# Token embedding, gated linear attention and a 4-bit feed-forward layer on eight cores: P first, its mean by TensorE, two folds ahead of the embeddings, loads that wait for no gather, and other sequences on all engines

## The chip, the cores and the metric

The kernel runs on the 8 cores of one Trainium2 chip. The work is split by tokens, every core runs the same program on its own 256 tokens with its own copy of the weights, and the cores don't speak to each other. The metric is the device time in microseconds of the slowest core, as the median of several runs.

## What is computed

A batch of 16 sequences of 128 token ids goes through one layer. The reference, cut to what matters:

```python
h = einsum('bse,me->bsm', E[token_ids], P)          # E 32000 x 128, P 512 x 128
h = h + attn(layernorm(h), w_in, w_out)
h = h + ffn(layernorm(h), gate_W, gate_s, up_W, up_s, down_W, down_s)

def attn(x, w_in, w_out):                            # 16 heads of 32
    q, k, v, a, g = split(x @ w_in.T, 5)             # w_in 2560 x 512
    q = q * rsqrt(mean(q * q over a head) + eps)
    u = tanh(k) * v
    a = clip(sigmoid(a + 2), 0.6, 0.9995)
    mem = scan along the sequence: mem = a * mem + u     # in chunks of 64
    y = sigmoid(g) * (q * mem) + (1 - sigmoid(g)) * v
    return y @ w_out.T

def ffn(x, ...):                                     # weights of 4 bits, scales per 32
    return (gelu(x @ Wg.T) * (x @ Wu.T)) @ Wd.T      # 512 -> 4096 -> 512
```

Ids of 32000 and more read the last row of E.

## The kernel before

Each core has two token tiles (t = 0, 1) of 128 tokens. The attention weights are never multiplied with the normed h as such. With pc = P minus its mean over the 512 model columns, x @ w_in.T equals (embedding scaled by 1/std of its h) @ (pc.T @ w_in.T). So the kernel makes ten products `fold(i)` of pc with a piece of w_in (512 KB each, 128 x 1024 f32), four f32 matmuls of 128x256 apiece; ScalarE copies the result from one of two PSUM banks into `wc` (`copy_wc`), and `make_piece(i)` multiplies it with the scaled, turned embeddings `embs_t`. The order of the pieces is q of unit 0 and 1, then a, k, v of unit 0, a, k, v of unit 1, then the gates; a unit is half of the model columns. P, pc, w_in and the embeddings lie in the buffer called `early`, which later holds feed-forward weights.

At the start the last row of E is spread over all rows of `emb` by TensorE and copied there by VectorE, the ids (1 KB) are loaded and turned into row numbers, and GpSimd issues two indirect gathers, one for each tile, which write only the rows of valid ids. P (256 KB) is turned by TensorE into `pt_sb`; its mean over the rows is made of a sum on VectorE (`p_sum`) and one product with a constant matrix `mean`; VectorE then subtracts it. The embeddings are turned (`turn_emb`), copied, multiplied with P (`make_h`), and VectorE and ScalarE make mean and standard deviation of h (`first_stats`, `first_std`); VectorE scales the embeddings (`scale_emb`), and TensorE turns them again (`turn_embs`).

Beside this, the scales of the feed-forward weights are loaded (`all_scales`, 128x1536 f32), their maximum is taken by VectorE and GpSimd (`gmax`), `scale_factors` and `undo_factors` make powers of two of it, ScalarE and VectorE split the scales into a high and a low f16 part, GpSimd stores both to DRAM (`scale_parts`, 768 KB), and after that loads them back for each of 8 groups, spread over partitions, into `scl`. The packed weights of a group (384 KB) are unpacked into 8-bit codes on VectorE (`unpack_shift`, `unpack_join`), converted to f16 by ScalarE (`convert(g, m)`, m being gate, up or down) and multiplied with the two scale parts by VectorE (`scale_high`, `scale_low`).

After the attention's scans TensorE adds `project(u, t)` (two f32 products each) to the sum that `open_sum(t)` has opened with h itself; `second_stats(t)` and what follows norm it, `turn_x2`, `x2_high` and `x2_low` make an f16 pair of it. The gate and up products of the first two steps are made for tile 0 while tile 1 is still on its way: 24 matmuls for each step and matrix, eight of them with `x2_high`, then four that also need `x2_low(0)`, and so twice. Then TensorE goes through 16 steps of gate, up and, two steps later, down products.

The order of the work is written by hand. Every engine runs its own list; semaphores set by name are what makes one wait for another, and a waiting instruction holds back all that stands behind it on its engine. SP issues all plain loads in one queue, and there it stopped twice: `load_w_in(1)` waited for the row numbers, and the scales with all loads behind them for `pool_zero`, which GpSimd sets when it has issued both gathers.

The lines of the profile that the text speaks of: L222 loads of w_in, L255 loads of `scl`, L262 gathers, L277 the store of the scale parts, L468 `turn_emb`, L472 `make_h`, L478 `open_sum`, L490 `fold`, L498 and L505 `make_piece` and the last piece, L530 `project`, L551 gate and up, L576 down, L714 `scale_high`, L719 `scale_low`, L850 `second_stats`, L865 `x2_low`, L872 the first instruction of a feed-forward step on VectorE.

Of the kernel before, what the change touches and what calls it, by code (L numbers as in the profile page):

```python
# [60 lines left out]
WARM_FIRST, WARM_P = 6, 2  # L61
# [31 lines left out]
def lm_layer(nc, ids, table, p_rows, w_in, w_out, all_scales, packed, scale_parts, out):  # L93
    with ExitStack() as ctx:
# [39 lines left out]
        def unit_buffer(i):  # L134
# [14 lines left out]
        p_sum = sb("p_sum", [P, P], F32)  # L149
# [22 lines left out]
        last_in, last_spread, emb_ready = sem("last_in"), sem("last_spread"), sem("emb_ready")  # L172
# [8 lines left out]
        p_summed, p_turned, pt_copied, mean_made, pc_ready = (  # L181
            sem("p_summed"), sem("p_turned"), sem("pt_copied"), sem("mean_made"), sem("pc_ready"))
# [37 lines left out]
        def _(sp):  # L220
# [7 lines left out]

            sp.dma_start(ids_sb[:, :], ids).then_inc(ids_in, 16)
            sp.dma_start(flat(p_sb), p_rows).then_inc(p_in, 16)  # L230
            load_w_in(0)

            sp.wait_ge(rows_ready, 1)
            load_w_in(1)
            sp.wait_ge(pool_zero, 1)
            sp.dma_start(flat(scales_sb), all_scales).then_inc(scales_in, 16)
            load_w_in(2)
            load_packed(0)
            load_w_in(3)
            load_packed(1)  # L240
            for j in range(4, N_PIECES):
                load_w_in(j)
            sp.dma_start(flat(w_out_sb), w_out).then_inc(w_out_in, 16)
            for g in range(2, GROUPS):
                load_packed(g)
# [6 lines left out]
        def _(pool):  # L252
# [6 lines left out]
            pool.wait_ge(emb_ready, 1)  # L259
# [27 lines left out]
        def _(act):  # L287
# [102 lines left out]
            nc.scalar.dma_start(last_row[:, :], table[VOCAB - 1:VOCAB, :]).then_inc(last_in, 16)  # L390
            act.wait_ge(zeros_ready, 1)
# [5 lines left out]
            copy_emb(1)  # L397
            first_std(0)
            first_std(1)
            copy_wc(1)  # L400
            copy_embs(0)
            copy_embs(1)
            square(0)
            copy_wc(2)
            square(1)
            act.wait_ge(s_up_ready, 1)
            act.wait_ge(scales_in, 16)
            for m in range(MATS):
                nc.scalar.activation(parts_sb[:, 0, m, :], scales_sb[:, m, :], ACT.Copy, scale=s_up[:, m:m + 1])\
                    .then_inc(scales_scaled, 1)  # L410
            copy_wc(3)
            query(0)
            act.wait_ge(sum_made, UNITS)
            nc.scalar.activation(flat(rms[:, :, :]), ps[:, SUM_BANK, 0:UNITS * SUMS], ACT.Sqrt, bias=bias[:, 2:3],
                                 scale=1.0 / HEAD_DIM).then_inc(rms_ready, 1)
            query(1)
            copy_wc(4)
            nc.scalar.activation(warm[:, 1:2], bias[:, 0:1], ACT.Sigmoid)
            decay(0)
            rates(0)  # L420
            copy_wc(5)
            key(0)
            value(0)
            convert(0, 0)
            copy_wc(6)
            decay(1)
            rates(1)
            copy_wc(7)
            key(1)
            value(1)  # L430
            copy_wc(8)
            copy_wc(9)
            nc.scalar.activation(sg[:, 0, :], piece(0, G), ACT.Sigmoid).then_inc(g_sig, 1)
            for t in range(TT):
                last_gate(t)
            convert(0, 1)
            nc.scalar.activation(warm[:, 2:3], bias[:, 0:1], ACT.Sqrt)
            second_std(0)
            second_norm(0)
            x2_high(0)  # L440
            convert(0, 2)
            convert(1, 0)
            second_std(1)
            second_norm(1)
            x2_high(1)
            nc.scalar.activation(warm[:, 3:4], bias[:, 0:1], ACT.Gelu_apprx_tanh)
            for t in range(TT):
                copy_h(t)
            for s in range(STEPS):
                g = s // 2 + 1  # L450
                ffn_gelu(s)
                if s % 2 == 0 and g < GROUPS:
                    convert(g, 1)
# [7 lines left out]
        def _(pe):  # L461
# [582 lines left out]
```

## Time and profile before

| what | us |
|---|---|
| median of 3 runs | 184.69 (184.63 to 184.77) |
| the profiled execution | 184.6 |
| its span on the slowest core, core 1 | 182.8 |
| spans of the 8 cores | 180.3 to 182.8 |
| TensorE busy in that span | 173.9 (95%) |
| VectorE busy | 134.2 (73%) |
| ScalarE busy | 89.6 (49%) |
| bytes moved on a core | 18.32 MB |

All rows of the profile are those of core 1 unless the text says otherwise. Times count from the start of the core's span. The chain of work goes back from the last instruction to what released it each time, so its pieces add up to the span. A wait is named by what came last. The time to landing of a DMA counts from its issue to its semaphore. An f32 matmul is recorded as two.

### The profile page before, as it was taken

What the parts mean: (1) busy time and instruction counts of PE and PEld (TensorE: products, weight loads), DVE (VectorE), ACT (ScalarE), POOL (GpSimd) and SP (SyncE); (2) the same over time, 40 slices, a digit from 0 to 9 for tenths busy, and PEclk for the clock granted to TensorE, in tenths of its full rate; (3) what the DMA queues carried; (4) which work ended last, traced back from release to release, by engine and by line L of the source; (5) the groups of instructions that cost most, each with busy time, mean ns of one, the idle gap of its engine ahead of it and who ended that gap; (6) DMA issues with size and microseconds to landing.
All of it is one profiled execution on the core that took longest, in us unless ns stands there. A gap on an engine that the chain in (4) does not pass through costs nothing.

```text
span 182.8 us, 3230 instructions; the slowest of 8 cores (180.3 to 182.8 us)
## 1 busy us (share of the span) xinstructions
PE 173.9 (95%) x1354; PEld 138.8 (76%) x1354; DVE 134.2 (73%) x204; ACT 89.6 (49%) x110; POOL 10.1 (5%) x19
## 2 busy tenths in 40 slices
PE   6859999999898999999999999999999999999994
PEld 3527898885268997878878787787878878787762
DVE  5307988699797999999999779597787953703113
ACT  3112559738386965738717715654561574111200
POOL 2500120020000100101001001000100000000000
PEclk9987999999999999999999999999999999999999
DMA  3789999969000333702705400600600000000003
GB/s 60 231 245 292 311 335 342 329 192 214 13 5 0 98 78 90 172 0 86 174 4 161 99 0 13 162 0 0 159 17 0 4 0 0 0 4 0 0 4 115
DMA packets 4976, 18.32 MB, mean 100 GB/s; under 512 B 707, under 2 KB 992, under 8 KB 4834
## 3 DMA queue, kind: packets, MB, share of 16 engines
q1 hardware_dynamic: 3600, 11.01, 19.1%
q0 software_dynamic: 1360, 7.11, 15.6%
q8 instruction: 11, 0.18, 0.4%
q14 instruction: 3, 0.02, 0.0%
q10 hardware_dynamic: 2, 0.00, 0.0%
HBM read 16.91 MB, written 1.31 MB: 100 GB/s over the span
## 4 chain that ended last, share of the span: by engine, by line
PE 88%; DVE 5%; DMA 3%; issue 1%; POOL 1%; ACT 0%; POOLq 0%; DVEq 0%
PE ps L551 45%; PE ps L576 23%; PE ps L490 9%; PE ps L498 4%; DMA early<-table,rows 3%; PE ps L530 2%; PE ps L472 2%; DVE w L714 1%; DVE w L719 1%; PE ps L478 1%; PE ps L514 1%; DVE stats L850 1%; POOL early L262 1%; PE ps L505 0%; PE ps L523 0%
## 5 line engine op out<-in xcount | busy, mean ns | idle before, releaser
L551 PE MATMUL ps<-x2T,w 128*128 128x256 f16 (+1 forms) x480 | 43.5, 251 | 0.6 <-DVE w L719 0.6
L551 PE MATMUL ps<-x2T,early 128*128 128x256 f16 x384 | 43.2, 273 | 0.0
L551 PEld LDWEIGHTS ps<-x2T,w 128*128 128x128 f16 x480 | 39.0, 98 | 4.6 <-DVE w L719 0.8
L551 PEld LDWEIGHTS ps<-x2T,early 128*128 128x128 f16 x384 | 37.6, 98 | 4.4
L872 DVE SCALAR_TENSOR_TENSOR region<-region,undo,ps 128x512 f32<-128x512 f32 x16 | 11.9, 743 | 24.3 <-PE ps L551 24.3
L388 ACT ACTIVATE region<-region 128x512 f16<-128x512 f32 x16 | 10.1, 631 | 33.8 <-DVE region L872 33.8
L299 ACT ACTIVATE early<-codes 128x2048 f16<-128x2048 fp8e4 x12 | 22.7, 1895 | 0.0
L299 ACT ACTIVATE w<-codes 128x2048 f16<-128x2048 fp8e4 x12 | 22.7, 1901 | 0.0
L576 PE MATMUL ps<-w,region 128*128 128x256 f16 (+1 forms) x144 | 22.1, 308 | 0.0
L576 PE MATMUL ps<-early,region 128*128 128x256 f16 (+1 forms) x144 | 21.8, 308 | 0.0
L381 ACT ACTIVATE region<-ps,undo 128x512 f32<-128x512 f32 x16 | 10.9, 681 | 22.1 <-PE ps L551 22.1
L490 PE MATMUL ps<-early 128*128 128x256 f32 x80 | 19.2, 388 | 0.3 <-DVE early L906 0.3
L576 PEld LDWEIGHTS ps<-w,region 128*128 128x128 f16 x144 | 14.1, 98 | 6.7
L576 PEld LDWEIGHTS ps<-early,region 128*128 128x128 f16 x144 | 14.1, 98 | 6.8
L490 PEld LDWEIGHTS ps<-early 128*128 128x128 f32 x80 | 15.3, 196 | 3.8 <-issue 1.0
L714 DVE TENSOR_TENSOR w<-w,scl 128x2048 f16<-128x2048 f16 x12 | 14.6, 1218 | 0.1
L714 DVE TENSOR_TENSOR early<-early,scl 128x2048 f16<-128x2048 f16 x12 | 14.6, 1216 | 0.0
L719 DVE TENSOR_TENSOR early<-early,scl 128x2048 f16<-128x2048 f16 x12 | 14.6, 1215 | 0.0
L719 DVE TENSOR_TENSOR w<-w,scl 128x2048 f16<-128x2048 f16 x12 | 14.6, 1215 | 0.0
L878 DVE TENSOR_TENSOR region<-region 128x512 f16<-128x512 f32 x16 | 10.9, 683 | 1.4 <-ACT region L388 1.4
L255 POOL DMA_DIRECT2D scl<-scale_parts x8 | 4.1, 519 | 97.4 <-DVE w L719 64.4
L498 PE MATMUL ps<-embs_t,wc 128*128 128x256 f32 x36 | 8.8, 381 | 0.0
(120 smaller groups left out, 141.7 us busy)
## 6 DMA issues: line engine op xcount, KB each, us to landing
scl<-scale_parts POOLq DMA_DIRECT2D x8, 768.0 KB, 5.9
early<-w_in SPq DMA_DIRECT2D x10, 512.0 KB, 12.7
packed_sb<-packed SPq DMA_DIRECT2D x8, 384.0 KB, 9.8
w_out_sb<-w_out SPq DMA_DIRECT2D x1, 1024.0 KB, 20.6
w<-all_scales SPq DMA_DIRECT2D x1, 768.0 KB, 7.0
scale_parts<-w POOLq DMA_DIRECT2D x1, 768.0 KB, 10.0
early<-p_rows SPq DMA_DIRECT2D x1, 256.0 KB, 4.2
out<-h SPq DMA_DIRECT2D x1, 256.0 KB, 2.1
```

Source lines behind the costliest of these rows:

```text
L255: nc.gpsimd.dma_start(scl[:, g % 2].rearrange("p s m w -> p (s m w)"), src)\
L299: nc.scalar.activation(slots[g % SLOTS][:, 1, m], src, ACT.Copy, scale=CODE_UNIT)\
L381: nc.scalar.activation(th[:, s % 2, :], ps[:, GATE_BANK + 2 * (s % 2), :], ACT.Gelu_apprx_tanh, scale=undo[:, 0:1]).then_inc(gelu_done, 1)
L388: nc.scalar.activation(inter[:, s % INTER_SLOTS, 0, :], th[:, s % 2, :], ACT.Copy).then_inc(inter_hi, 1)
L490: last = nc.tensor.matmul(ps[:, FOLD_BANK + i % 2, 0:UCP], pc[:, kt, :], w_in_sb[:, i, kt, :], start=(kt == 0), stop=(kt == KT - 1))
L498: last = nc.tensor.matmul(dst, wc[:, i % WC_SLOTS, c * P:(c + 1) * P], embs_t[:, :].rearrange("p (t s) -> p t s", t=TT), start=True, stop= ...
L551: last = nc.tensor.matmul(ps[:, GATE_BANK + 2 * b + m, i * TOK + first:i * TOK + first + count], w[:, ws, m, kt // 2, at:at + P], x2T[:, x ...
L576: last = nc.tensor.matmul(ps[:, bank, 0:count], inter[:, b, xs, at:at + P], w[:, ws, 2, i, col:col + count], start=(s == 0 and i == 0 and ...
L714: V_.tensor_tensor(by_half(slots[g % SLOTS][:, 0, m]), by_half(slots[g % SLOTS][:, 1, m]), scl[:, g % 2, 0, m, :].unsqueeze(1).broadcast_t ...
L719: V_.tensor_tensor(low, low, scl[:, g % 2, 1, m, :].unsqueeze(1).broadcast_to([P, 4, GW]), ALU.mult)\
L872: V_.scalar_tensor_tensor(th[:, b, :], th[:, b, :], undo[:, 1:2], ps[:, GATE_BANK + 2 * b + 1, :], ALU.mult, ALU.mult).then_inc(inter_read ...
L878: V_.tensor_tensor(inter[:, i, 1, :], th[:, s % 2, :], inter[:, i, 0, :], ALU.subtract)\
```

## The change

P is loaded ahead of the ids. Its mean is no longer a sum on VectorE and one product: TensorE multiplies each of the four blocks of P with the constant matrix and adds them up in PSUM, ahead of the turning of P. The two idle products between them (`keep_warm(WARM_P)`) are gone.

```diff
+            pe.wait_ge(p_in, 16)
+            for kt in range(KT):
+                last = nc.tensor.matmul(ps[:, MEAN_BANK, 0:P], mean[:, :], p_sb[:, kt, :], start=(kt == 0),
+                                        stop=(kt == KT - 1))
+            last.then_inc(mean_made, 1)
             pe.wait_ge(ident_ready, 1)
-            pe.wait_ge(p_in, 16)
             for kt in range(KT):
                 last = nc.tensor.transpose(ps[:, PT_BANK, kt * P:(kt + 1) * P], p_sb[:, kt, :], ident[:, :])
             last.then_inc(p_turned, 1)
-            pe.wait_ge(p_summed, 1)
-            nc.tensor.matmul(ps[:, MEAN_BANK, 0:P], mean[:, :], p_sum[:, :], start=True, stop=True)\
-                .then_inc(mean_made, 1)
-            keep_warm(WARM_P)
             pe.wait_ge(pc_ready, 1)
             fold(0)
+            fold(1)
             turn_emb(0)
             pe.wait_ge(pt_copied, 1)
             turn_emb(1)
             make_h(0)
             make_h(1)
-            fold(1)
+            fold(2)
+            fold(3)
             turn_embs(0)
             turn_embs(1)
-            fold(2)
+            fold(4)
             pe.wait_ge(embs_copied, TT)
             make_piece(0)
             make_piece(1)
-            fold(3)
...
-            for t in range(TT):
-                open_sum(t)
+            open_sum(0)
             pe.wait_ge(w_out_in, 16)
             pe.wait_ge(y_ready, 1)
             project(0, 0)
             pe.wait_ge(y_ready, 2)
             project(1, 0).then_inc(attn_made, 1)
+            open_sum(1)
             project(0, 1)
             turn_x2(0)
```

GpSimd no longer waits for `emb_ready` by name (the row numbers come behind that copy on VectorE). From the second group on, `unpack_shift` waits ahead of its third instruction until the codes of the group before are joined.

SP's queue before, from its start; `early` is P or w_in, `w` here is the buffer of the scales:

```order
L229 DMA ids_sb<-ids 128x2
L230 DMA early<-p_rows 128x512
L222 DMA early<-w_in 128x1024 x2
L236 DMA w<-all_scales 128x1536
L222 DMA early<-w_in 128x1024
L227 DMA packed_sb<-packed 128x3072
L222 DMA early<-w_in 128x1024
L227 DMA packed_sb<-packed 128x3072
L222 DMA early<-w_in 128x1024 x6
L243 DMA w_out_sb<-w_out 128x2048
```

And now:

```order
L228 DMA early<-p_rows 128x512
L229 DMA ids_sb<-ids 128x2
L221 DMA early<-w_in 128x1024 x2
L232 DMA w<-all_scales 128x1536
L221 DMA early<-w_in 128x1024 x2
L226 DMA packed_sb<-packed 128x3072
L221 DMA early<-w_in 128x1024
L226 DMA packed_sb<-packed 128x3072
L221 DMA early<-w_in 128x1024 x4
L242 DMA w_out_sb<-w_out 128x2048
L221 DMA early<-w_in 128x1024
```

P went ahead of the ids, the pieces 2 and 3 of w_in both ahead of the first packed group, and w_out ahead of the last piece. The waits at the second piece and at the scales are gone.

TensorE before, from the turning of P to the first pieces (`early` is P, w_in or the embeddings):

```order
L597 MATMUL ps<-ident,early 128x128 x4
L600 MATMUL ps<-p_sum,mean 128x128
L464 MATMUL ps<-zeros 128x512 x2
L490 MATMUL ps<-early 128x256 x4
L468 MATMUL ps<-ident,early 128x128 x2
L472 MATMUL ps<-early,emb_t 128x512 x2
L490 MATMUL ps<-early 128x256 x4
L482 MATMUL ps<-ident,early 128x128 x2
L490 MATMUL ps<-early 128x256 x4
L498 MATMUL ps<-embs_t,wc 128x2x128 x4
```

And now:

```order
L605 MATMUL ps<-early,mean 128x128 x4
L610 MATMUL ps<-ident,early 128x128 x4
L499 MATMUL ps<-early 128x256 x8
L477 MATMUL ps<-ident,early 128x128 x2
L481 MATMUL ps<-early,emb_t 128x512 x2
L499 MATMUL ps<-early 128x256 x8
L491 MATMUL ps<-ident,early 128x128 x2
L499 MATMUL ps<-early 128x256 x4
L507 MATMUL ps<-embs_t,wc 128x2x128 x4
```

Two folds stand ahead of the embeddings instead of one, two behind h instead of one, and the fifth ahead of the first pieces, where it was the third.

VectorE before, from the last scan's end to the first statistics of tile 1:

```order
L813 SCALAR_TENSOR_TENSOR region<-region 128x256
L820 SCALAR_TENSOR_TENSOR region<-region 128x256
L850 BN_STATS stats<-ps 128x6
L854 BN_AGGR mv<-stats 128x2
L826 TENSOR_TENSOR region<-region 128x256
L859 RECIPROCAL rstd<-rstd 128x1
L860 SCALAR_TENSOR_TENSOR shift<-mv,rstd 128x1
L832 TENSOR_TENSOR region<-region 128x256
L837 TENSOR_TENSOR region<-region 128x256
L714 TENSOR_TENSOR w<-w,scl 128x2048
L719 TENSOR_TENSOR w<-w,scl 128x2048
L865 TENSOR_TENSOR x2T<-ps,x2T 128x4x128
```

And now, with L725 and L730 for `scale_high` and `scale_low`, L840 for `query_memory` (L820 before), L870 for the statistics and L885 for `x2_low`; the first row stands ahead of the second tile's last scan:

```order
L725 TENSOR_TENSOR w<-w,scl 128x2048
L828 SCALAR_TENSOR_TENSOR region<-region 128x256
L833 SCALAR_TENSOR_TENSOR region<-region 128x256
L870 BN_STATS stats<-ps 128x6
L874 BN_AGGR mv<-stats 128x2
L840 SCALAR_TENSOR_TENSOR region<-region 128x256
...
L857 TENSOR_TENSOR region<-region 128x256
L730 TENSOR_TENSOR w<-w,scl 128x2048
L725 TENSOR_TENSOR w<-w,scl 128x2048
L730 TENSOR_TENSOR w<-w,scl 128x2048
L885 TENSOR_TENSOR x2T<-ps,x2T 128x4x128
```

The first `scale_high` moved ahead of the statistics, `query_memory` behind them, and three scalings instead of two stand between the last y and `x2_low(0)`.

The maximum of the scales, `scale_factors` and `undo_factors` moved on VectorE ahead of and between the first statistics and the scaling of the embeddings; the split of the scales on ScalarE ahead of `copy_embs`; and on ScalarE the copies of `wc`, the squares, rates, keys, values, conversions and copies of h stand in another order, with each `convert` mostly one place earlier.

## Rows read from the trace of the kernel before

**Rows 1.** The cores: span and mean granted TensorE clock.

```profile
core 1: 182.8 us, clock 0.991
...
core 6: 182.0 us, clock 1.000
```

**Rows 2.** The chain that ended last, core 1: start us, us, what.

```profile
17.48 1.73 PE ps L490 x8
...
42.62 1.72 PE ps L478 x4
44.34 3.52 PE ps L530 x8
...
47.88 0.71 DVE stats L850
...
56.38 1.51 PE ps L551 x24
```

**Rows 3.** TensorE's timeline, core 1: start us, us, engine, line, tiles, count, idle before.

```profile
7.71 1.99 PE L490 MATMUL ps<-early 128*128 128x256 f32 x8 [0.35 <-DVE early L906]
...
11.82 0.30 PE L468 MATMUL ps<-ident,early 128*128 128x128 f32 x1 [2.00 <-DMA early<-table,rows]
...
52.91 2.84 PE L551 MATMUL ps<-x2T,w 128*128 128x128 f16 x48
```

**Rows 4.** Stretches, core 1: length, busy of each engine, PEclk, DMA share, GB/s.

```profile
0.00:4.00 4.00, 2.23 (x7) 1.35 (x8) 2.18 (x14) 1.49 (x2) 1.14 (x5) 1.00 0.25 24
4.00:6.00 2.00, 2.00 (x8) 0.77 (x6) 0.89 (x3) 0.00 (x0) 1.00 (x1) 1.00 0.95 329
10.00:14.00 4.00, 2.18 (x4) 0.99 (x5) 0.53 (x1) 0.57 (x3) 0.00 (x0) 0.80 0.91 263
14.00:20.00 6.00, 6.00 (x25) 4.71 (x24) 5.07 (x13) 1.31 (x5) 0.81 (x1) 0.85 0.97 295
0.00:19.80 19.80, 15.38 (x54) 9.64 (x55) 9.55 (x29) 4.22 (x11) 4.69 (x10) 0.91 0.74 214
```

**Rows 5.** TensorE's timeline, core 5: the third fold.

```profile
15.88 1.99 PE L490 MATMUL ps<-early 128*128 128x256 f32 x8 [0.78 <-DMA early<-w_in]
```

**Rows 6.** DMAs issued from 0 to 3 us, core 1: KB each, us to landing.

```profile
early<-w_in SPq DMA_DIRECT2D x1, 512.0 KB, 5.2
early<-p_rows SPq DMA_DIRECT2D x1, 256.0 KB, 4.2
...
ids_sb<-ids SPq DMA_DIRECT2D x1, 1.0 KB, 1.7
```

**Rows 7.** GpSimd's timeline, core 1: second gather, store of the scale parts, their loads.

```profile
6.53 1.02 POOL L262 DMA_INDIRECT early<-table,rows  x1 [0.27 <-issue]
...
26.41 1.23 POOL L277 DMA_DIRECT2D scale_parts<-w  x1 [6.84 <-DVE w L743]
36.65 1.08 POOL L255 DMA_DIRECT2D scl<-scale_parts  x2 [9.02 <-DMA scale_parts<-w]
```

**Rows 8.** The gathers' line, core 1: us to landing of the two.

```profile
DMA to landing us min/median/max: 4.4/4.8/5.2
```

**Rows 9.** SP's timeline, core 1: the issue of piece 3 of w_in.

```profile
9.00 1.25 SPq L222 DMA_DIRECT2D early<-w_in  x1
```

**Rows 10.** DMAs issued from 8.6 to 10 us, core 1.

```profile
early<-w_in SPq DMA_DIRECT2D x1, 512.0 KB, 10.8
```

**Rows 11.** VectorE's timeline, core 1, ahead of and in the tail.

```profile
45.26 0.42 DVE L808 SCALAR_TENSOR_TENSOR region<-region 128x256 f32<-128x256 f32 x1
...
50.30 1.22 DVE L714 TENSOR_TENSOR w<-w,scl 128x2048 f16<-128x2048 f16 x1
...
52.57 0.68 DVE L865 TENSOR_TENSOR x2T<-ps,x2T 128x512 f16<-128x512 f32 x1
```

**Rows 12.** DMAs issued from 36.6 to 37.2 us, core 1.

```profile
scl<-scale_parts POOLq DMA_DIRECT2D x2, 768.0 KB, 9.2
```

**Rows 13.** The page's groups of instructions: busy, mean ns, idle before.

```profile
L872 DVE SCALAR_TENSOR_TENSOR region<-region,undo,ps 128x512 f32<-128x512 f32 x16 | 11.9, 743 | 24.3 <-PE ps L551 24.3
```

More of the change, by code:

```diff
@@ L60 @@
 X2_BANK, GATE_BANK = 2, 4
-WARM_FIRST, WARM_P = 6, 2
+WARM_FIRST = 6
 HEADS = P // HEAD_DIM
@@ L390, in _, with split_scales, query_rms, first_gate @@
             nc.scalar.dma_start(last_row[:, :], table[VOCAB - 1:VOCAB, :]).then_inc(last_in, 16)
+            def split_scales():
+                act.wait_ge(s_up_ready, 1)
+                act.wait_ge(scales_in, 16)
+                for m in range(MATS):
+                    nc.scalar.activation(parts_sb[:, 0, m, :], scales_sb[:, m, :], ACT.Copy, scale=s_up[:, m:m + 1])\
+                        .then_inc(scales_scaled, 1)
+            def query_rms():
+                act.wait_ge(sum_made, UNITS)
+                nc.scalar.activation(flat(rms[:, :, :]), ps[:, SUM_BANK, 0:UNITS * SUMS], ACT.Sqrt, bias=bias[:, 2:3],
+                                     scale=1.0 / HEAD_DIM).then_inc(rms_ready, 1)
+            def first_gate():
+                nc.scalar.activation(sg[:, 0, :], piece(0, G), ACT.Sigmoid).then_inc(g_sig, 1)
             act.wait_ge(zeros_ready, 1)
@@ L397, in _ @@
             copy_emb(1)
+            copy_wc(1)
             first_std(0)
+            copy_wc(2)
             first_std(1)
-            copy_wc(1)
+            split_scales()
             copy_embs(0)
+            copy_wc(3)
             copy_embs(1)
             square(0)
-            copy_wc(2)
+            query(0)
             square(1)
[L406 to L415, printed above, removed]
             query(1)
             copy_wc(4)
+            query_rms()
             nc.scalar.activation(warm[:, 1:2], bias[:, 0:1], ACT.Sigmoid)
+            rates(0)
             decay(0)
-            rates(0)
             copy_wc(5)
+            value(0)
             key(0)
-            value(0)
+            rates(1)
             convert(0, 0)
             copy_wc(6)
+            copy_wc(7)
             decay(1)
-            rates(1)
-            copy_wc(7)
             key(1)
+            copy_wc(8)
             value(1)
-            copy_wc(8)
             copy_wc(9)
-            nc.scalar.activation(sg[:, 0, :], piece(0, G), ACT.Sigmoid).then_inc(g_sig, 1)
-            for t in range(TT):
-                last_gate(t)
+            first_gate()
+            last_gate(0)
             convert(0, 1)
+            last_gate(1)
             nc.scalar.activation(warm[:, 2:3], bias[:, 0:1], ACT.Sqrt)
+            convert(0, 2)
             second_std(0)
@@ L444, in _ @@
             second_norm(1)
+            copy_h(0)
             x2_high(1)
+            convert(1, 1)
             nc.scalar.activation(warm[:, 3:4], bias[:, 0:1], ACT.Gelu_apprx_tanh)
-            for t in range(TT):
-                copy_h(t)
+            copy_h(1)
             for s in range(STEPS):
@@ L451, in _ @@
                 ffn_gelu(s)
-                if s % 2 == 0 and g < GROUPS:
+                if s % 2 == 0 and 1 < g < GROUPS:
                     convert(g, 1)
@@ L621, in _ @@
             sum_squares(1)
-            fold(4)
-            fold(5)
             pe.wait_ge(q_copied, 1)
             make_piece(3)
+            fold(5)
             pe.wait_ge(q_copied, 2)
             make_piece(4)
+            turn_rates(0)
             fold(6)
-            turn_rates(0)
             pe.wait_ge(a_sig, 1)
@@ L632, in _ @@
             fold(7)
+            fold(8)
             pe.wait_ge(k_tanh, 1)
@@ L637, in _ @@
             turn_rates(1)
-            fold(8)
             fold(9)
@@ L892, in _ @@
             dve.wait_ge(last_spread, 1)
-            V_.tensor_copy(emb, ps[:, LAST_BANK, 0:P].unsqueeze(1).broadcast_to([P, TT, P])).then_inc(emb_ready, 1)
+            own.mark(V_.tensor_copy(emb, ps[:, LAST_BANK, 0:P].unsqueeze(1).broadcast_to([P, TT, P])))
             dve.wait_ge(ids_in, 16)
@@ L902, in _ @@
             V_.memset(warm[:, 3:4], 0.0).then_inc(ident_ready, 1)
-            dve.wait_ge(p_in, 16)
-            V_.tensor_reduce(p_sum[:, :], p_sb.rearrange("p k e -> p e k"), AX_X, ALU.add).then_inc(p_summed, 1)
             dve.wait_ge(mean_made, 1)
```

67 lines of the change are left out of this document (36 added, 31 removed).

## The prediction, made before the changed kernel ran

> **What bounds the kernel now.** I read the cores first: the slowest, core 1, spans 182.8 us at a mean granted clock of 0.991, core 6 has 182.0 at 1.000 [rows 1]. The profiled execution took 184.6 us, so 1.8 us lie outside the span, and it stands 0.1 under the median of 184.69. Next the chain that ended last [rows 2]. Its second half is TensorE (PE) in the feed-forward part without a gap; nothing in the change shortens that. Ahead of it PE works densely from the third fold at 17.48 to the first projection at 44.34, finishes tile 0 of the attention sum at 47.86, and then VectorE (DVE) carries the chain from `second_stats` at 47.88 to the gate products at 56.38. So the time is set by two things: when the dense stretch starts, and how long the DVE tail is. What comes before the dense stretch is a wait: PE's timeline shows 2.00 us idle until the second gather has landed, from 9.8 to 11.8 [rows 3], and the windows show the granted clock at 0.80 and 0.85 of full in the two stretches after that idle [rows 4], so for a part of them it stood on the lower of its two levels, 1.2 instead of 2.4 GHz. On core 5 the third fold waits 0.78 us for its piece of w_in [rows 5]: loads are the second thing that binds here.
>
> **Part by part.** *P first, mean by TensorE.* Removed are the sum of P on DVE and two idle products; added are three more small f32 products. Fold 0 starts at 7.71 now [rows 3]; P lands 0.43 us earlier than its 1.17+4.2 = 5.4, but piece 0 of w_in keeps its issue at 1.64 and lands at 6.8 [rows 6]. I take 0.5 us earlier, between 0 and 0.9 (fold 0 can't be ahead of that landing). It only makes the wait for the embeddings longer, so it is worth nothing by itself.
>
> *Two folds ahead of the embeddings.* A fold costs 1.73 us (eight records of the chain [rows 2]). Folds 0 and 1 run 7.2 to 10.8. The second gather was issued at 6.53 [rows 7] and took 5.2 us [rows 8]: 11.7. The ids are now issued behind P. Alone they land 1.7 us after issue, which costs nothing; at worst they land with P, 4.9 instead of 2.4 [rows 6], and the gathers move by 2.5. P is a small load, so I take 0.9: embeddings at 12.6, with 11.7 and 14.2 as ends. Then two products for h (1.73, as long as a fold), folds 2 and 3 (3.46), and turns and copies (0.6): by this path fold 4 could start at 18.4.
>
> *No load waits any more, and the order of loads.* Fold 4 now stands ahead of all pieces, so PE needs five pieces of w_in where it needed three before its first `make_piece`. Ahead of and with piece 4 in SP's queue are P 0.26 MB, five pieces 2.62, the scales 0.79 (128 x 1536 f32 by shape) and one packed group 0.39: 4.06 MB. Bytes moved and bytes landed differ: piece 3 was issued at 9.00 and took 10.8 [rows 9, 10], so it landed at 19.8, when 214 GB/s x 19.8 us = 4.24 MB had moved [rows 4] for 3.57 MB queued up to it. I add this 0.66, so piece 4 lands when 4.72 MB have moved. 0.10 MB move in the first 4 us; after that the rate of a full queue counts: 4.62 MB at 329 GB/s (4 to 6 us) is 14.0 us, at 263 (10 to 14 us) 17.6, at 295 (14 to 20 us) 15.7 [rows 4]. That gives 18.0, 21.6 and 19.7. The best row was taken with nothing else in flight, the middle one is the longest and full; I take it with a little credit for the good start, 19.5. It is later than the 18.4 of the embeddings' path: **the loads take the place of the gathers as what PE waits for**, some 1.1 us, and late ids or the lower clock in that stretch are mostly hidden behind it.
>
> *The dense stretch.* From fold 2 to the first projection it was 44.34 - 17.48 = 26.86 us [rows 2]. From fold 4 on it lacks two folds (3.46) and one of the two `open_sum` products (half of 1.72), which moved behind project(1, 0): 22.54. At its end PE needs y of unit 0. From the second `turn_rates` PE has 4.3 us left (fold 9, piece 8, the last piece, one open sum); DVE has norm_q, key, weigh, scan, query and less at half size, then gate and add in full, 4.7 by the rows' lengths of 0.42 at half size [rows 11] and 0.7 in full. So PE waits 0.4 there (0 to 1.0). Four projections take 3.52. `second_stats(0)` starts at X + 22.54 + 0.4 + 3.52 + 0.02 = X + 26.5, X being the start of fold 4.
>
> *The tail.* Before, from stats to the gate products that waited on `scale_low(0, 1)`: 56.38 - 47.88 = 8.50. 48 of 96 products of token tile 0 were left to do then, at 2.84 us per 48 [rows 3]: 11.3 us until they are done. After, DVE does query_memory inside this path (+0.42) and one scaling earlier, ahead of stats, but `x2_low(0)` now stands behind three scalings instead of two: the tail of before reached x2_low at 52.57, 4.69 after stats, with two scalings in it (2.27 from 50.30) [rows 11]. Now it is 4.69 + 0.42 + 1.14 + its own 0.68 = 6.9. PE has done 8 of the 96 by then and needs 88 more, 5.2: 12.1. I take 0.7 **lost** here (0.4 to 1.0): the scaling that went ahead was not what PE waited for, x2_low is. Moved copies on ScalarE (ACT) cost nothing: they lie beside folds and waits. Sum: span = X + 26.5 + (182.8 - 47.88) + 0.7 = X + 162.1, time = X + 163.9. With X = 19.5: **183.4 us**, 1.3 under the median. Core 6 and core 1 differ in before by the clock mostly; afterwards all wait for the same kind of load.
>
> **Rivals.** *Loads in time (0.20).* If the rate of the first microseconds holds, X is set by the embeddings' path, 17.8 to 18.6, and the time is 181.7 to 182.5. For it: the 329 GB/s row. Against it: fourteen microseconds of lower rows.
>
> *Loads late (0.15).* At 263 GB/s or with gathers between them X is 20.3 to 21.6: 184.2 to 185.5, mostly around no change. For it: the row, and core 5's wait although only 2.62 MB stood in SP's queue up to that piece.
>
> *Late embeddings, the side that is slower (0.12).* The gathers now start into a full queue, and their ids come behind P. If they land at E, fold 4 starts at E + 5.8, and at E + 7.3 where the idle before them again lowers the clock (about 1.5 us by the windows at 0.80 over 4 and 0.85 over 6 us, 0.8 + 0.9 lost, part of it outside the path). With the clock lowered it is slower than before by more than 0.2% from E = 13.9 on; E = 14.3, one w_in load of 1.8 us more in front of the gather than I took, gives X = 21.6 and 185.5. For it: idle of about 1.8 us is left by my own sum, and 2.00 us lowered the clock on core 1. Against it: the gathers took 4.4 and 5.2 us [rows 8] with loads already in flight. The Trainium skill (DMA: Bandwidth & Descriptors, Queues, rings and completion order) says that a DMA engine takes turns between its queues by whole packets of several descriptors, so that a small gather waits out a packet of the big load; it is the reason one would give for this rival, and speaks against letting loads run ahead of the gathers. No row of before shows the gathers under a full queue.
>
> *Scale factors late (0.10).* `scale_high(0, 0)` now stands ahead of work that attention needs, and waits for the broadcast scales. Store and load took 26.41 to 36.65 and 9.2 us [rows 7, 12]. The packed group lands about 18, unpack and split put the store at 22, so the scales land near 41.5. DVE wants them at about 43.5, 2.5 us ahead of stats. If the store shares the queue badly and they come at 45, the price is 1.0 to 1.5 us: 184.4 to 184.9.
>
> **How the numbers follow.** My own case, 183.0 to 184.1, has 0.43. Fast side: own case 0.43, loads in time 0.20, and small parts of late scales (0.04) and late loads (0.03) under 184.32, the bound of 0.2%, which is about what a measurement of this kernel can tell from no change: 0.70. Within 0.2%: late loads 0.06, late scales 0.05, late embeddings 0.03: 0.14. Slower: late embeddings 0.09, late loads 0.06, late scales 0.01: 0.16. The range 181.8 to 185.2 leaves out about a third of the fast case and the ends of the slow ones, 0.15 in all.
>
> **What would show it.** Right: a PE wait on `early<-w_in` ahead of the fifth fold near 19 to 20 us; no wait on the second gather beyond 13; stats 26.5 us after that fold; the span's end 135.6 after stats; PE idle ahead of the ninth product of the first gate group, released by x2T. Wrong: fold 4 released by ACT or DVE (embeddings' path), the clock under 0.9 after 14 us, DVE idle ahead of the first scaling until `scl` lands, or waits of PE inside the feed-forward part, which I cost at nothing because DVE sat idle for 24 us there in front of PE's products [rows 13].

## The result and the profile after

The changed kernel takes **211.26 us** (median of 4, 210.34 to 218.06); the kernel before, run beside it on the same chip, 184.73 (184.63 to 208.38 in 4). The ratio is **1.144**, with a 95% interval of 1.139 to 1.149: slower, where the prediction said 1.3 us faster. The view of the cores shows where this comes from before anything else is read. It is the view of [rows 1], now of the changed kernel:

```profile
core 0: 182.2 us, clock 0.999
core 1: 182.4 us, clock 1.000
core 2: 209.5 us, clock 0.851
core 3: 209.9 us, clock 0.851
core 4: 207.6 us, clock 0.856
core 5: 207.8 us, clock 0.856
core 6: 182.0 us, clock 1.000
core 7: 182.5 us, clock 1.000
```

Four cores end at 182, as in the kernel before; four end 26 us later, with a mean granted clock of 0.85. They come in neighbouring pairs: 2 with 3, 4 with 5. In this kernel the disturbed executions are the result, so they are counted here: a pair is called fallen when its two cores end beyond 195 us (the 208.38 of the kernel before has no spans by core on record, and stands neither in a count below nor in the ratio). The page of core 3, its 40 slices of 5.2 us each:

```profile
PE   6959999999989999999999999999999999999994
...
PEclk9986888888888888888888888888888889999999
```

The clock falls in the third slice to 8 tenths, dips to 6, and comes back in the 34th, at 173 to 174 us, although TensorE (PE) stays as busy there as before. By stretches, core 4 has the fall, core 6 has not (columns: length, PE busy and products, granted clock, DMA share, GB/s):

```profile
core 4: us, PE busy (x), PEclk, DMA share, GB/s
2.00:8.00 6.00, 5.67 (x22) 1.00 0.84 209
8.00:12.00 4.00, 3.73 (x16) 1.00 0.92 300
12.00:14.00 2.00, 0.41 (x2) 0.88 1.05 290
14.00:22.00 8.00, 8.00 (x29) 0.81 1.00 340
...
30.00:170.00 140.00, 139.07 (x977) 0.81 0.25 66
```

Core 6:

```profile
14.00:22.00 8.00, 8.00 (x36) 1.00 0.99 330
...
30.00:170.00 140.00, 137.79 (x1174) 1.00 0.26 65
```

In 140 us core 4 makes 977 products and core 6 makes 1174, a ratio of 0.83. Read in slices of 0.1 us, core 4 has 0.81 in every one from 14 to 22 us, so this is no mean of two others: it is a third level of the granted clock beside 1.2 and 2.4 GHz (0.50 and 1.00); the kernel before showed only these two in its profile. Longer waits of the other engines follow from it and don't cause it: on core 3 the group of [rows 13] stands idle for 42.2 us instead of 24.3, always behind PE.

```profile
L892 DVE SCALAR_TENSOR_TENSOR region<-region,undo,ps 128x512 f32<-128x512 f32 x16 | 11.9, 747 | 42.2 <-PE ps L560 41.9
```

What the change does where the clock stays up is read from core 0, the timeline of [rows 3] (L499 is `fold`, L477 `turn_emb`, L481 `make_h`, L539 `project`, L560 gate and up):

```profile
8.17 3.72 PE L499 MATMUL ps<-early 128*128 128x256 f32 x16 [0.17 <-DVE early L924]
12.48 0.33 PE L477 MATMUL ps<-ident,early 128*128 128x128 f32 x1 [0.60 <-DMA early<-table,rows]
13.78 0.30 PE L477 MATMUL ps<-ident,early 128*128 128x128 f32 x1 [0.97 <-DMA early<-table,rows]
13.92 1.88 PE L481 MATMUL ps<-early,emb_t 128*128 128x512 f32 x4
15.64 3.62 PE L499 MATMUL ps<-early 128*128 128x256 f32 x16
19.09 0.38 PE L491 MATMUL ps<-ident,early 128*128 128x128 f32 x2
19.31 1.89 PE L499 MATMUL ps<-early 128*128 128x256 f32 x8
...
42.66 3.67 PE L539 MATMUL ps<-w_out_sb,region 128*128 128x512 f32 x8 [0.48 <-DVE region L857]
...
51.39 0.61 PE L560 MATMUL ps<-x2T,w 128*128 128x128 f16 x8
53.46 3.75 PE L560 MATMUL ps<-x2T,w 128*128 128x128 f16 x64 [1.46 <-DVE x2T L885]
```

`second_stats(0)` on that core, in VectorE's timeline, and the gathers' landing (the view of [rows 8]; the second was issued at 6.96 and took 6.7):

```profile
46.37 0.70 DVE L870 BATCH_NORM_STATS2 stats<-ps 128x6 f32<-128x512 f32 x1 [0.53 <-PE ps L539]
```

```profile
DMA to landing us min/median/max: 6.7/6.9/7.0
```

### The profile page after: what moved, and what is told of

It is laid out like the page before. It is cut to its first block, busy times and chain, and to the rows that moved or that the text cites. A ratio compares the mean times of both kernels' runs of the same rounds, so it can differ in the third digit from the quotient of the medians.

```text
span 209.9 us, 3235 instructions; the slowest of 8 cores (182.0 to 209.9 us)
## 1 busy us (share of the span) xinstructions
PE 201.6 (96%) x1358; PEld 154.8 (74%) x1358; DVE 134.2 (64%) x203; ACT 89.8 (43%) x110; POOL 9.0 (4%) x19
## 4 chain that ended last, share of the span: by engine, by line
PE 88%; DMA 5%; DVE 4%; issue 1%; POOL 1%; SPq 0%; ACT 0%; POOLq 0%; DVEq 0%
PE ps L560 46%; PE ps L585 22%; PE ps L499 8%; PE ps L507 5%; DMA early<-table,rows 4%; PE ps L539 2%; PE ps L481 2%; DMA ids_sb<-ids 1%; DVE w L730 1%; PE ps L523 1%; POOL early L261 1%; DVE w L725 1%; PE ps L514 1%; PE ps L487 1%; PE ps L532 1%
## 5 line engine op out<-in xcount | busy, mean ns | idle before, releaser
L560 PE MATMUL ps<-x2T,w 128*128 128x256 f16 (+1 forms) x480 | 51.8, 279 | 0.8 <-DVE x2T L885 0.8
L560 PEld LDWEIGHTS ps<-x2T,w 128*128 128x128 f16 x480 | 44.0, 108 | 8.2 <-DVE x2T L885 1.0
L560 PE MATMUL ps<-x2T,early 128*128 128x256 f16 x384 | 48.2, 292 | 0.0
L560 PEld LDWEIGHTS ps<-x2T,early 128*128 128x128 f16 x384 | 40.0, 104 | 6.9
L892 DVE SCALAR_TENSOR_TENSOR region<-region,undo,ps 128x512 f32<-128x512 f32 x16 | 11.9, 747 | 42.2 <-PE ps L560 41.9
L585 PE MATMUL ps<-w,region 128*128 128x256 f16 (+1 forms) x144 | 25.5, 339 | 0.0
L585 PE MATMUL ps<-early,region 128*128 128x256 f16 (+1 forms) x144 | 24.0, 329 | 0.0
L585 PEld LDWEIGHTS ps<-w,region 128*128 128x128 f16 x144 | 15.3, 106 | 8.9 <-issue 5.5
L499 PE MATMUL ps<-early 128*128 128x256 f32 x80 | 21.6, 426 | 0.1
L499 PEld LDWEIGHTS ps<-early 128*128 128x128 f32 x80 | 17.0, 217 | 3.9 <-issue 0.9
L725 DVE TENSOR_TENSOR w<-w,scl 128x2048 f16<-128x2048 f16 x12 | 14.6, 1219 | 0.0
L730 DVE TENSOR_TENSOR w<-w,scl 128x2048 f16<-128x2048 f16 x12 | 14.6, 1219 | 0.0
L725 DVE TENSOR_TENSOR early<-early,scl 128x2048 f16<-128x2048 f16 x12 | 14.6, 1219 | 0.0
L730 DVE TENSOR_TENSOR early<-early,scl 128x2048 f16<-128x2048 f16 x12 | 14.6, 1219 | 0.0
L507 PE MATMUL ps<-embs_t,wc 128*128 128x256 f32 x36 | 10.9, 442 | 0.0
```

What stands on the lines that cost most here:

```text
L499: last = nc.tensor.matmul(ps[:, FOLD_BANK + i % 2, 0:UCP], pc[:, kt, :], w_in_sb[:, i, kt, :], start=(kt == 0), stop=(kt == KT - 1))
L507: last = nc.tensor.matmul(dst, wc[:, i % WC_SLOTS, c * P:(c + 1) * P], embs_t[:, :].rearrange("p (t s) -> p t s", t=TT), start=True, stop= ...
L560: last = nc.tensor.matmul(ps[:, GATE_BANK + 2 * b + m, i * TOK + first:i * TOK + first + count], w[:, ws, m, kt // 2, at:at + P], x2T[:, x ...
L585: last = nc.tensor.matmul(ps[:, bank, 0:count], inter[:, b, xs, at:at + P], w[:, ws, 2, i, col:col + count], start=(s == 0 and i == 0 and ...
L725: V_.tensor_tensor(by_half(slots[g % SLOTS][:, 0, m]), by_half(slots[g % SLOTS][:, 1, m]), scl[:, g % 2, 0, m, :].unsqueeze(1).broadcast_t ...
L730: V_.tensor_tensor(low, low, scl[:, g % 2, 1, m, :].unsqueeze(1).broadcast_to([P, 4, GW]), ALU.mult)\
```

## The experiments

Two questions: is the fall of the clock due to the kernel, and to which part of it. The runs came in five groups, each with the kernel before beside it: A (e1 to e4) and B (e5 to e8) on one chip, C (e9 to e12) and D (e13 to e15) on a second, E (e16 to e18) on a third. Fallen pairs are counted over all executions, four pairs in each.

| run | kernel | us, median (range) | executions with a fallen pair | pairs |
|---|---|---|---|---|
| | before, in A, B, C, D, E | 184.3, 184.8, 185.7, 185.6, 185.1 | 1/7, 0/7, 2/7, 1/6, 3/7 | 10/136 |
| first | changed | 211.26 (210.34 to 218.06) | 4/4 | 7/16 |
| e1 | changed, again | 210.78 (210.47 to 211.01) | 6/6 | 17/24 |
| e2 | changed, fold 1 back | 214.36 (213.85 to 214.65) | 4/4 | 15/16 |
| e3 | changed, loads wait | 211.45 (210.67 to 212.44) | 6/6 | 13/24 |
| e4 | before, loads free | 212.62 (188.22 to 213.72) | 5/6 | 12/24 |
| e5 | before, fold 1 ahead | 211.65 (210.94 to 211.95) | 6/6 | 19/24 |
| e6 | before, gathers late | 187.68 (187.21 to 188.13) | 0/4 | 0/16 |
| e7 | e2, idle filled with zeros | 212.11 (211.26 to 212.47) | 6/6 | 12/24 |
| e8 | changed, no zero products first | 187.82 (185.88 to 210.45) | 1/5 | 2/20 |
| e9 | changed, both parts back | 188.66 (187.72 to 218.39) | 1/4 | 2/16 |
| e10 | before, zeros for fold 1 | 185.89 (185.75 to 210.42) | 1/4 | 1/16 |
| e11 | e4 with a pause | 188.77 (187.53 to 189.28) | 0/4 | 0/16 |
| e12 | changed, three zero products first | 210.07 (187.01 to 217.72) | 3/4 | 4/16 |
| e13 | changed, pause between the folds | 189.51 (189.44 to 222.49) | 1/4 | 2/16 |
| e14 | changed, third time | 210.57 (209.60 to 211.37) | 6/6 | 12/24 |
| e15 | e13 and a second pause | 190.73 (190.62 to 190.98) | 0/4 | 0/16 |
| e16 | e4 again | 188.56 (187.64 to 218.68) | 2/5 | 2/20 |
| e17 | e11 again | 189.26 (188.53 to 219.70) | 1/4 | 1/16 |
| e18 | e5 again | 211.22 (210.25 to 211.44) | 5/5 | 8/20 |

**Is it chance?** e1 and e14 are the changed kernel, with no edit.

> The changed kernel once more, unaltered. In its first four executions two or four cores, always neighbours in pairs, ran at a granted clock of 0.82 to 0.86 from about 12.5 us on and took 207 to 216 us; the other cores took 182.0 to 182.8. Theory 'start pattern' (something this kernel does in its first 12 us lowers the clock of a pair): again in nearly every execution, 208 to 218 us. Theory 'chance' (it strikes any kernel alike): in about 5 of the 8 executions seen so far of both kernels, so mixed here, and as often in the kernel before beside it.

> The changed kernel itself, a third time, as the control of the two others: 12 to 20 of 24 pairs, 210.0 to 211.6 us, if its share belongs to the kernel; fewer than 8 of 24 if the earlier share belonged to that chip or hour.

All 16 executions of the changed kernel, those of e1 and e14 on two chips, have a fallen pair, 36 of 64 pairs; of the kernel before 7 of 34 executions and 10 of 136 pairs have. It is a share, not a switch: which pair falls differs from execution to execution, but with four pairs and the slowest core as the metric one is enough. Chance and a bad chip are out.

**Which part?** e2 puts the second fold back behind `make_h`, e3 puts SP's two waits back, e4 takes them out of the kernel before.

```diff
 e2                          e3
-            fold(1)         +            sp.wait_ge(rows_ready, 1)
             turn_emb(0)     +            sp.wait_ge(pool_zero, 1)
 ...
+            fold(1)
```

> The changed kernel with the second fold put back behind the two products for h; loads as changed. Theory 'TensorE' (two folds back to back with the mean's products ahead of them, no gap from 2.9 to 12 us, lower the clock): no or rare lowered clock, cores at 183.0 to 184.2 span (one fold later, in part covered). Theory 'loads' (the full load queue beside the folds lowers it): still 207 to 218. Theory 'chance': as the kernel before on the same chip.

> The changed kernel with SP's two waits back at the second piece of w_in and at the scales. Theory 'loads': the lowered clock is gone or rare, cores at 182 to 184 span, since pieces 3 and 4 then land 2 us later. Theory 'TensorE': still 207 to 218. Theory 'chance': as the kernel before.

> The kernel before with SP's two waits taken out and nothing else. Theory 'loads': 207 to 218 in most executions. Theory 'TensorE': as the kernel before, 184 to 186, the gathers landing 1 to 2 us later and TensorE idle for it. Theory 'chance': as the kernel before.

None of the single theories held: with either half undone pairs fall, and the loads alone brought it into the kernel before on this chip. But they seem to be two falls. In e3, as in the changed kernel, the cores of the profiled execution fell between 12 and 14 us; in e2 and e4 between 23 and 27. One pair fits neither: in e14, the changed kernel again, it fell at 19. Of the kernel before, and of e8, e9, e10, e12, e13, e16 and e17, no fallen execution was profiled, so when their pairs fell is not known. Core 3 of e4, by stretches:

```profile
8.00:12.00 4.00, 2.35 (x9) 1.00 0.93 303
12.00:14.00 2.00, 0.97 (x4) 1.00 1.04 328
14.00:22.00 8.00, 7.98 (x36) 1.00 1.00 327
22.00:24.00 2.00, 2.00 (x14) 0.95 0.95 324
24.00:30.00 6.00, 6.00 (x28) 0.81 1.03 329
```

**The first fall.** e5 is the kernel before with one line moved, e10 puts zeros where e5 has the fold.

```diff
 e5                          e10
             fold(0)                      fold(0)
+            fold(1)         +            keep_warm(8)
             turn_emb(0)                  turn_emb(0)
 ...
-            fold(1)
```

> The kernel before with one line moved: the second fold of P ahead of the first turn of the embeddings. Loads and gathers stay as they were, so TensorE goes from its first zero product through two folds with no gap of over 1 us until about 12 us. Theory 'unbroken run' (products without a gap from 2.9 to about 12 us bring the 0.81 level): most executions have a pair of cores at 0.81 from 12 to 14 us on, over 10 of 24 pairs, about 210 us. Theory 'it takes the loads too' (0.81 needs the loads and the products together): as the kernel before, at most 2 of 24 pairs and 184.0 to 185.0 us. Theory 'chance': 1 of 28 pairs again. Cores that keep their clock should end within 0.5 us of those of the kernel before, 181.5 to 183.

> The kernel before with eight products of zeros (128x512) between the first fold and the first turn of the embeddings, where e5_before_fold1 had the second fold: about as long (1.9 us), but of zeros. Theory 'busy is busy': the unbroken run of TensorE is what counts, whatever it multiplies, so over 10 of 24 pairs fall at 12 to 14 us, about 211 us. Theory 'real operands': products of zeros don't bring the fall, at most 2 of 24 pairs, 184.5 to 186.0 us (up to 0.9 us of the turn moved behind the zeros).

These two runs are the closest to each other. Core 2 of both, first e5, then e10: TensorE's timeline (L490 `fold`, L464 zero products), and under it the stretches (columns as above):

```profile
7.72 4.18 PE L490 MATMUL ps<-early 128*128 128x256 f32 x16
...
12.37 2.25 PE L472 MATMUL ps<-early,emb_t 128*128 128x512 f32 x4 [0.26 <-ACT emb_t L309]
```

```profile
8.00:12.00 4.00, 4.00 (x18) 1.00 0.83 258
12.00:14.00 2.00, 1.74 (x6) 0.91 0.88 274
14.00:22.00 8.00, 6.50 (x25) 0.81 0.97 306
```

```profile
7.72 2.52 PE L490 MATMUL ps<-early 128*128 128x256 f32 x8
10.08 1.89 PE L464 MATMUL ps<-zeros 128*128 128x512 f16 x8
11.81 0.38 PE L468 MATMUL ps<-ident,early 128*128 128x128 f32 x2
```

```profile
8.00:12.00 4.00, 4.00 (x18) 1.00 0.91 256
12.00:14.00 2.00, 1.74 (x6) 1.00 0.98 269
14.00:22.00 8.00, 7.98 (x39) 1.00 1.00 306
```

PE is busy for the whole of 8 to 12 us in both, loads and gathers wait as before in both. With the f32 products of the second fold in the second half of it 19 of 24 pairs fall, with zeros 1 of 16. So it isn't enough that TensorE is busy: it counts what it multiplies there. The zero products are also f16 and 512 columns wide where the fold is f32 and 256 wide, so whether the zeros do it or the number format is not told apart. The Trainium skill (TensorE: Matmul & The Clock Gate, Part 1: The HAM clock gate) states a peak-current limit that takes a die to 13/16 of the clock, 0.8125, once three of its cores run dense matmuls, and that operands of zeros don't trip it. The level (0.81) agrees with the rows, and the zeros do as far as e10 goes; that a whole die falls does not, here it is pairs; that it holds while the load lasts does not either, since it ended at 173 with the same work going on.

e5 and e10 ran on different chips. On that of e10 the changed kernel fell too (e14, 12 of 24 pairs), and the kernel before beside e10 had 4 of 28. e18 repeats e5 on a third chip.

> The kernel before with the second fold ahead of the first turn, as in e5_before_fold1. Theory 'the kernel does it': over 12 of 24 pairs, 211 to 212 us. Theory 'that chip did it': at most 4 of 24 pairs.

All 5 executions fell again, though 8 of 20 pairs only. Together with e1, e3, e14 and the first result: wherever the second fold stands ahead of the turns behind six zero products, with no added pause between the folds, at least one pair fell in 33 of 33 executions. e8 and e12 take zero products from the start.

```diff
-WARM_FIRST = 6
+WARM_FIRST = 0      (e12: 3)
```

> The changed kernel without its six zero products at the start, so TensorE begins with the sum for the mean of P at about 5 us in place of 2.9 us and the unbroken run up to 12 us is 2 us shorter. Theory 'unbroken run from the start': the run is too short by 12 us, so fewer pairs fall there, at most 6 of 24, and if none does the time is 184.0 to 185.5 us, since the zero products lie beside loads. Theory 'dense products of the folds': the folds are what counts, so the pairs fall as before, 12 to 20 of 24, at 12 to 15 us, and the time stays at 210.5 to 211.5 us. A side effect either way: the mean and the first fold run at the lower clock (0.5) for longer, up to 1.5 us, with the gathers at 13.8 us as cover.

> The changed kernel with three zero products at the start in place of six (none in e8_no_first_warm). Theory 'rate of the folds': in e8_no_first_warm both folds ran at the lower rate (5.6 to 5.7 us for the sixteen products in place of 3.7) and 2 of 20 pairs fell; with three zero products TensorE reaches its full rate before or in the folds, so their products take 3.7 to 4.5 us and the pairs fall again, over 10 of 24, about 211 us, at 12 to 14 us. Theory 'zero products count' (fewer of them, fewer falls, whatever the folds' rate): 3 to 10 of 24 pairs.

On most cores PE now stands idle for about 1 us ahead of the first fold, and on 9 of the 16 cores of the two profiles the two folds take 5.4 to 6.3 us instead of 3.7. That is the length that products have at the lower of the two usual levels: eight of them took 3.78 us in e13 at a granted clock of 0.50. But the granted clock of e8's core 0 reads 1.00 in these stretches, so the lower rate is read from the products and not from the clock. Core 0 of e8:

```profile
7.69 6.08 PE L499 MATMUL ps<-early 128*128 128x256 f32 x16 [1.02 <-DMA early<-w_in]
```

2 of 20 and 4 of 16 pairs fall, in 1 of 5 and 3 of 4 executions; the kernel before had 4 of 28 pairs beside e12. With the same products at the lower rate on many cores it comes more seldom; the earlier zero products are fewer too, so the two aren't told apart. It doesn't make a better kernel: e8 without a fallen pair is 1.010 of before (1.004 to 1.016), as cores at the lower level later end at 184 to 186 us.

e13 lets the second fold wait for the third piece of w_in, e15 adds a wait ahead of the fifth.

```diff
             fold(0)
+            pe.wait_ge(w_in_in[2], 16)
             fold(1)
 ...
+            pe.wait_ge(embs_copied, TT)      (e15 alone)
             fold(4)
```

> The changed kernel with one wait added: the second fold waits for the third piece of w_in, so that TensorE pauses for 1 to 2 us at about 10 us, under the cover of the gathers (13.8 us). Theory 'unbroken full-rate products bring the fall at 12 to 14 us': with the pause none falls there. If that was the only way, at most 3 of 24 pairs and 184.0 to 186.0 us; if the early loads bring the second kind of fall in its place, 8 to 16 of 24 pairs from 23 to 26 us on and about 212 us. Theory 'the pause doesn't matter': pairs fall at 12 to 14 us as in the changed kernel, 12 to 20 of 24.

> The kernel with the pause between the first two folds, and one more: the fifth fold waits for the copies of the turned embeddings, some 0.7 us of idle time at 19 us. Theory 'a pause breaks the dense stretch' (as in e11_free_gap, 0 of 16 pairs): at most 3 of 24 pairs, 184.7 to 186.7 us. Theory 'loads': it does as e13_pause does.

2 of 16 and 0 of 16 pairs, beside 12 of 24 without a pause in the same group. But the pause was 2.5 to 4.5 us, not the 1 to 2 that I expected, and on core 7, as on four others, the fold behind it ran at the lower level (granted clock 0.50):

```profile
8.10 1.99 PE L499 MATMUL ps<-early 128*128 128x256 f32 x8 [0.34 <-DVE early L925]
14.41 3.78 PE L499 MATMUL ps<-early 128*128 128x256 f32 x8 [4.32 <-DMA early<-w_in]
```

So whether a pause at full rate would do stays open. Neither makes a better kernel than the one before: without a fallen pair they take 1.023 (1.012 to 1.033) and 1.030 (1.022 to 1.038) of it.

**The second fall.** e6 delays the gathers of the kernel before by one wait, and with them the loads that wait for the gathers; e7 fills e2's idle time with zero products; e11 moves one wait in e4 so that PE pauses at 17 to 18 us.

```diff
 e6 (GpSimd, ahead of the gathers)         e11
+            pool.wait_ge(w_in_in[0], 16)  +            pe.wait_ge(embs_copied, TT)
 e7 (behind fold(0); 3 more later)                      fold(2)
+            keep_warm(7)                  -            pe.wait_ge(embs_copied, TT)
```

> The kernel before with one wait added: GpSimd issues no gather before the first piece of w_in has landed (about 10.4 us), so that the gathers land some 4 us later and TensorE stands still longer between the first fold and the first turn. Nothing else is changed. Theory 'long idle, then dense' (a gap of 3 us and more ahead of the dense stretch is what brings the 0.81 level in the kernels with one fold ahead): over 8 of 24 pairs at 0.81, from 10 us after the dense stretch starts, about 212 us. Theory 'loads': the loads still wait for the gathers and the queues are emptier than before, so at most 2 of 24 pairs, and the time is the kernel before plus the delay of the gathers, 187.5 to 189.5 us.

> The kernel with the second fold back behind make_h, and TensorE's idle time ahead of the two turns of the embeddings filled with zero products (7 and 3 of 512 columns, about 1.5 and 0.7 us at full clock). Theory 'a busy start of any kind': filling takes the idle away, so it behaves as the changed kernel does: 0.81 from 12 to 14 us on instead of from 24 on, 12 to 20 of 24 pairs, about 211 us. Theory 'idle alone': without the gap the pairs keep their clock, at most 3 of 24, and the time is 184.0 to 186.0 us. Theory 'loads too early': no difference to the run without the filler, 15 of 16 pairs and onset at 24 to 26 us.

> The kernel before with the loads of w_in free of the gathers, as in e4_before_free, and one wait of TensorE moved one fold forward: the third fold waits for the copies of the turned embeddings, some 0.4 to 0.8 us of idle time at 15 to 17 us, where the kernel before has its wait for w_in. Theory 'missing pause': the pause breaks the dense stretch that ran from 13 us to the fall at 23.5, so at most 3 of 24 pairs fall and the time is 185.5 to 188 us. Theory 'loads themselves' (the traffic of the early loads, or the late gathers): the pause changes nothing, 8 to 16 of 24 pairs as before, about 212 us.

The idle time alone is not it: core 3 of e6 has PE busy for 2.32 of the 4 us from 8 to 12, core 3 of e4 for 2.35, and e6 has 0 of 16 pairs. (What differs is the traffic: 46 GB/s there in e6, 303 in e4.) It is at 1.015 of before, the price of late gathers. Filling it doesn't help either: e7 has 12 of 24, and on the pair of its profile the fall is at 23.1 and 23.3 us, just ahead of e2's 23.8 to 26.1. The pause of e11 went with 0 of 16, which looked like the cause. The control took that back:

> The kernel before with the loads of w_in free of the gathers, as in e4_before_free. Theory 'the kernel does it': 8 to 16 of 24 pairs, about 212 us. Theory 'that chip did it': at most 3 of 24 and 186 to 189 us.

> The same with the third fold behind the copies of the turned embeddings, as in e11_free_gap, on the same chip now as the run without that pause. Theory 'the pause keeps the clock': at most 2 of 24 pairs, 187.5 to 189.5 us. Theory 'chip': as many pairs as e16_free_again.

On the third chip the free loads without a pause brought 2 of 20 pairs, with it 1 of 16, and the kernel before had 4 of 28 there. So the second fall goes with the early loads on the first chip (39 of 64 pairs in e2, e4 and e7, 1 of 56 of before in both groups) and is not told from before on the third. Its cause is open. e9 undoes both parts of the changed kernel:

> The changed kernel with both large parts undone: the second fold behind make_h, and the loads of w_in behind the gathers. What is left of the change is P first, its mean by TensorE and the other sequences. Theory 'either half': a second fold at full rate before 12 us or loads that don't wait each bring the 0.81 level, and with neither no pair falls, at most 2 of 24, 183.5 to 185.5 us. Theory 'something else in the change' (P first, the mean by TensorE, the tail): pairs fall still, over 8 of 24, about 211 us. The cores that keep their clock tell what the rest of the change is worth: 181.0 to 183.0 us in the median, the kernel before 181.8.

2 of 16 pairs, no more than before beside it (4 of 28): P first, its mean by TensorE and the tail don't bring the fall by themselves. Its undisturbed cores end at 184.7 in the median, 2.7 later than those of before (182.0), which I had not expected; core 4 shows what with:

```profile
14.85 3.72 PE L501 MATMUL ps<-early 128*128 128x256 f32 x16 [0.35 <-DMA early<-w_in]
...
19.82 1.99 PE L501 MATMUL ps<-early 128*128 128x256 f32 x8 [1.03 <-DMA early<-w_in]
```

The changed order wants five pieces of w_in ahead of the first `make_piece`; with waiting loads they are late.

## Why the prediction was wrong

**The missing step** is the one that decided. Under "two folds ahead of the embeddings" the second fold was costed by its length alone, as filling for idle time that only helps. The sum held the granted clock at the levels seen before, and no rival had it lower for long; the list of what would show it wrong has "the clock under 0.9 after 14 us", without a price. The runs put 0.81 for some 160 us in its place, +25.6 us on core 4 against core 6, and e5 and e18 show that this one moved line is enough for it. The range of 181.8 to 185.2 had no room for it, since all its cases were about who waits for whom before 20 us.

**Two folds ahead, and the embeddings.** I had them at 12.6 with 14.2 as end. On core 0 the second gather took 6.7 us and its turn started at 13.78. The rival "late embeddings" (0.12) was the right mechanism in that: gathers under a full queue took 6.7 to 7.0 us there instead of 4.4 to 5.2 [rows 8]. Its start of fold 4, E + 5.8, came out as E + 5.5: 19.31.

**Loads take the gathers' place.** Wrong as mechanism, right in number. X was 19.5 predicted, 19.31 measured, but no wait on w_in stands ahead of the fifth fold; `turn_embs` runs straight into it. The queue was faster than the 295 GB/s row near which I put X: 298, 344 and 328 GB/s on core 0 in 8 to 12, 12 to 14 and 14 to 20 us, the last column of its stretches (length, busy of each engine, granted clock and DMA share ahead of it).

```profile
8.00:12.00 4.00, 3.72 (x17) 2.96 (x16) 0.11 (x1) 0.98 (x2) 0.44 (x2) 1.00 0.96 298
12.00:14.00 2.00, 0.55 (x3) 0.39 (x4) 1.75 (x1) 0.28 (x1) 0.00 (x0) 1.00 1.03 344
14.00:20.00 6.00, 6.00 (x27) 4.50 (x27) 4.71 (x20) 3.28 (x9) 0.37 (x1) 1.00 0.99 328
```

**The dense stretch.** Predicted X + 26.5, measured 46.37 - 19.31 = 27.06. The wait for y was 0.48 (0.4 predicted), the four projections and the step to stats 3.71 instead of 3.54, and the rest 22.87 instead of 22.54: the term is 0.3 too small.

**The tail.** Predicted 135.6 from stats to the end, measured 182.2 - 46.37 = 135.8. (The loss in the tail was taken as 0.7, though its own lines, 12.1 against 11.3, give 0.8.) PE waits 1.46 us ahead of the ninth product of the first gate group, released by x2T, as said. Scale factors were not late.

**Span.** X + 162.1 was right to 0.8 (19.31 + 162.9 = 182.2). Yet even where the clock stays up the gain is not there: such cores end at 182.4 to 182.8 in the median of e1 and e14, those of the kernel before at 181.8 to 182.0. The step that failed is in the base: "core 6 and core 1 differ in before by the clock mostly; afterwards all wait for the same kind of load". The sum started from core 1, which had its third fold at 17.48 because it had been at the lower level. On other cores of before it starts earlier: core 0 spans 181.3 with it at 15.78.

```profile
15.78 1.99 PE L490 MATMUL ps<-early 128*128 128x256 f32 x8 [0.34 <-DMA early<-w_in]
```

15.78 + 26.86, my own length of that stretch, is 42.64. On that core the first projection and `second_stats(0)` of before stand at

```profile
42.74 5.38 PE L530 MATMUL ps<-w_out_sb,region 128*128 128x512 f32 x12
...
46.44 0.70 DVE L850 BATCH_NORM_STATS2 stats<-ps 128x6 f32<-128x512 f32 x1 [1.01 <-PE ps L530]
```

and the changed kernel's core 0 has them at 42.66 and 46.37. So up to the statistics the reordering gains 0.1 us on an undisturbed core, and behind them the longer tail loses more: 181.3 - 46.44 = 134.9 before, 135.8 now. The lower level that made core 1 late still comes in the changed kernel: cores 2 and 3 of e14 end at 184.6 and 185.3 with clock 0.991.

None of the variants beats the kernel before; the nearest, e10, is at 1.001 of it (0.996 to 1.007).

## What to carry to other kernels

Filling idle time of TensorE at the start is not free by itself: ask what the granted clock will do, and look at it on every core before any wait is read. When a gain is summed from the slowest core, take the same sum on an undisturbed core as well: what made the slowest one slow may not be in the code. A share of executions is a measurement too, but it needs its control on the same chip: one conclusion here (the pause of e11) looked settled until it was repeated.

## What the hardware showed that I had not expected

- A third level of the granted clock, 0.81. It held for 158 to 161 us in all nine profiled executions that have it, wherever it began (13 to 173 on core 4, 19 to 178 on core 4 of e14, 26 to 187 on core 0 of e2), and ended while TensorE went on as before. The fallen cores come as neighbours: 0-1, 2-3, 4-5, 6-7, and where both are fallen it held equally long on both to 0.1 us. What sets this length is not shown.
- A busy share doesn't tell the fall: at the same one, f16 products of zeros in the place of an f32 fold kept the clock in 15 of 16 pairs.
- The levels add up. Core 3 of the changed kernel has 0.63 as its mean from 14 to 20 us, as it stood at 0.50 for a part of it, and ends 2.3 us behind core 4.
- Two gathers of 128 rows took 6.6 to 8.1 us to land over the eight cores with the load queue full, 3.5 to 5.2 with loads held back.
